# Zeros written first, and matmuls on zeros from the first microsecond, in an eight-core MoE-attention-MoE kernel

## The diff under test

GpSimd's write of `zeros` moves from the sixteenth place among the constants to the first. TensorE waits for that write alone and then begins 15 matmuls on it (13 before). The constants' counts move by one; `first_sums` waits for all 17 as before. The 14 matmuls on zeros between `x_transpose` and the sums of tile 2 go; 12 now stand behind those sums, ahead of `layer1`, and 5 more between its second and third tile. In all 32 in place of 27.

```diff
         @block.gpsimd
+            pool.memset(zeros[:], 0.0).then_inc(consts, 1)
             pool.memset(ident[:], 0.0).then_inc(consts, 1)
...
-            pool.wait_ge(consts, 1)
+            pool.wait_ge(consts, 2)
             pool.affine_select(out=ident[:], ...).then_inc(consts, 1)
-            pool.wait_ge(consts, 2)
+            pool.wait_ge(consts, 3)
             pool.affine_select(out=lower[:], ...).then_inc(consts, 1)
-            pool.memset(zeros[:], 0.0).then_inc(consts, 1)
-            pool.wait_ge(consts, 10)
+            pool.wait_ge(consts, 11)
             pool.affine_select(out=ident16[:], ...).then_inc(consts, 1)
...
         @block.tensor
-            pe.wait_ge(consts, 16)
-            warm(pe, 0, 13)
+            pe.wait_ge(consts, 1)
+            warm(pe, 0, 15)
             first_sums(pe, 0)
             first_sums(pe, 1)
             x_transpose(pe, 0)
-            warm(pe, 1, 14)
             first_sums(pe, 2)
+            warm(pe, 1, 12)
             pe.wait_ge(w1_ready[1], 2)
             layer1(pe, 0, 0)
             layer1(pe, 0, 1)
+            warm(pe, 1, 5)
             layer1(pe, 0, 2)
             layer1(pe, 0, 3)
             x_transpose(pe, 1)
```

## The computation

```python
def ffn(xf):                       # 4 experts, top 2
    scores = xf @ gate_W + gate_b  # (tokens, 4)
    weights = softmax(top_2(scores))
    h = relu(layernorm(xf @ W1[e] + b1[e]) * g1[e] + be1[e])
    y = layernorm(h @ W2[e] + b2[e]) * g2[e] + be2[e]
    return sum(weights * y of the two experts) + xf

def attn(xn):                      # gated complex linear recurrence
    q, k, v, a, g = (rmsnorm(xn) * gamma) @ (wq, wk, wv, wa, wg)
    a = sigmoid(|a|) * exp(i * angle(a))
    y = scan(y_t = a_t * y_{t-1} + k_t * v_t)
    return (q * real(y) * silu(g)) @ wo

x = x + 0.5 * ffn(layernorm(x)); x = x + attn(layernorm(x)); x = x + 0.5 * ffn(layernorm(x))
```

## The kernel as it stood

| | before |
|---|---|
| time, 3 runs | 196.26, 197.26, 198.0 us |
| profiled execution: time / span of slowest core | 197.0 / 195.3 us (core 2) |
| spans of cores 0 to 7 | 189.1, 193.8, 195.3, 193.6, 194.5, 195.0, 194.8, 194.2 us |
| mean granted TensorE clock, cores 0 to 7 | 0.995 to 0.998 |
| PE busy, share of span | 179.7 us, 92% |
| ACT / DVE / POOL busy | 149.8 / 129.7 / 71.6 us |
| matmuls on zeros, L252 | 174, 22.9 us |

### Profiler output for the unedited kernel

One profiled execution on the slowest core, in us unless ns is written; L12 is line 12 of the kernel. 1 busy time (PEld: TensorE's weight loads), 2 busy tenths in 40 slices (PEclk: granted clock), 3 DMA queues, 4 the chain that ended last, 5 costly groups with the idle time before them and its releaser, 6 DMA issues.

```text
span 195.3 us, 3021 instructions; the slowest of 8 cores (189.1 to 195.3 us)
## 1 busy us (share of the span) xinstructions
PE 179.7 (92%) x880; PEld 137.5 (70%) x889; DVE 129.7 (66%) x330; ACT 149.8 (77%) x455; POOL 71.6 (37%) x125
## 2 busy tenths in 40 slices
PE   3999899999899999999999999699998999999970
PEld 2565467686676778888887888578766688677850
DVE  1245947553687938918879489799685967068295
ACT  2512399996998879999989999954678985689960
POOL 8200008200219153369773925050500152006850
PEclk9999999999999999999999999999999999999997
DMA  5991000483000000000000000000000000000001
GB/s 135 268 261 42 0 5 4 112 214 107 0 3 2 2 0 0 5 0 0 0 0 2 3 0 0 3 0 2 0 0 0 3 0 2 0 0 3 27 27 55
DMA packets 6552, 6.28 MB, mean 32 GB/s; under 512 B 947, under 2 KB 6407, under 8 KB 6536
## 3 DMA queue, kind: packets, MB, share of 16 engines
q1 hardware_dynamic: 6432, 6.08, 11.2%
q0 software_dynamic: 96, 0.01, 0.1%
q10 hardware_dynamic: 8, 0.00, 0.0%
HBM read 5.54 MB, written 0.52 MB: 31 GB/s over the span
## 4 chain that ended last, share of the span: by engine, by line
PE 45%; ACT 20%; DVE 12%; issue 10%; DMA 4%; POOL 4%; SPq 3%; DVEq 0%; ACTq 0%; POOLq 0%
PE bank L331 14%; PE bank L284 9%; PE bank L577 6%; DMA x<-in_x 4%; PE bank L314 3%; PE bank L856 3%; PE bank L252 3%; ACT junk L505 3%; ACT hT L525 2%; PE bank L604 2%; PE bank L854 2%; SPq L981 2%; ACT junk L497 2%; DVE x L462 1%; DVE phi L655 1%
## 5 line engine op out<-in xcount | busy, mean ns | idle before, releaser
L284 PE MATMUL bank<-w,xT 128*128 128x260 f32 (+2 forms) x144 | 45.4, 457 | 1.9 <-ACT xT L483 0.9
L331 PE MATMUL bank<-w,hT 128*128 128x256 f32 x192 | 45.4, 379 | 0.5
L331 PEld LDWEIGHTS bank<-w,hT 128*128 128x128 f32 x192 | 36.5, 190 | 6.4 <-issue 1.0
L284 PEld LDWEIGHTS bank<-w,xT 128*128 128x128 f32 x144 | 26.0, 190 | 14.3 <-issue 8.4
L252 PE MATMUL bank<-zeros 128*128 128x256 bf16 x174 | 22.9, 293 | 3.2 <-POOL zeros L1010 3.2
L525 ACT ACTIVATE hT<-bank,cols 128x256 f32<-128x256 f32 x48 | 23.8, 572 | 2.4 <-PE bank L314 2.3
L252 PEld LDWEIGHTS bank<-zeros 128*128 128x128 bf16 x174 | 18.3, 105 | 7.3 <-POOL zeros L1010 3.2
L505 ACT ACTIVATE junk<-bank 128x256 bf16<-128x256 f32 x48 | 18.1, 389 | 6.6 <-PE bank L284 6.6
L428 DVE TENSOR_TENSOR shared<-bank,g2b 128x512 f32<-128x512 f32 x24 | 16.5, 687 | 9.4 <-ACT junk L497 9.3
L497 ACT ACTIVATE junk<-bank 128x256 bf16<-128x256 f32 x48 | 17.9, 383 | 2.9 <-PE bank L331 2.7
L411 DVE TENSOR_SCALAR shared<-bank,r_a 128x256 f32<-128x256 f32 x24 | 10.5, 479 | 7.9 <-ACT r_a L471 7.9
(11 more groups left out here) (171 smaller groups left out, 346.9 us busy)
## 6 DMA issues: line engine op xcount, KB each, us to landing
w<-in_L_ffn_W SPq DMA_DIRECT2D x8, 256.0 KB, 5.0
x<-in_x SPq DMA_DIRECT2D x4, 256.0 KB, 7.0
g2b<-in_L_ffn_g SPq DMA_DIRECT2D x1, 512.0 KB, 8.4
out_x<-x SPq DMA_DIRECT2D x4, 128.0 KB, 1.8
w_ar<-in_L_attn_wa SPq DMA_DIRECT2D x1, 256.0 KB, 3.7
w_ai<-in_L_attn_wa SPq DMA_DIRECT2D x1, 256.0 KB, 3.8
w_k<-in_L_attn_wk SPq DMA_DIRECT2D x1, 256.0 KB, 5.5
w_v<-in_L_attn_wv SPq DMA_DIRECT2D x1, 256.0 KB, 6.4
```

The lines of the kernel that those rows point to most:

```text
L284: m = pe.matmul(bank_of("l1", r, n)[:, 0:end - first], xT[r % 2][:, tok], w1[:, k, first:end], start=k == 0, stop=k == KT - 1, skip_group_ ...
L331: m = pe.matmul(bank[:, (e % 2) * D:(e % 2 + 1) * D], hT[r % 2][:, e, tok], w2[:, h, e * D:(e + 1) * D], start=False, stop=e % 2 == 1 and ...
```

## A guess before measuring

TensorE's pace, differing by core, was taken to bound the start. Half-pace sums plus later zeros put the third tile 1.8 to 3.6 us late; taking 2.2, 197.3 + 2.2 = 199.5 us, range 191.5 to 201.5.

## Timing with the edit

The kernel now needs 0.66% more time.

| | before | after |
|---|---|---|
| median time | 197.0 us (13 runs) | 198.42 us (13 runs) |
| ratio | | 1.0066, 95% interval 1.0036 to 1.0097 |
| profiled execution: time / span of slowest core | 197.0 / 195.3 us (core 2) | 198.11 / 196.4 us (core 0) |
| sums of tile 0 begin, over the cores | 6.08 to 6.96 us | 5.48 to 7.24 us |
| third tile of the first layer begins, over the cores | 17.29 to 21.95 us | 19.35 to 23.25 us |

The account below looks back on a forecast made before the run.

Parts of the forecast that it names:

- The start bounds the end: First layer's third tile to kernel end: an early gain reaches the end in full, but the slowest core sets the time.
- The earlier start buys at most half a microsecond and ends in a gap: Kernel start: 15 matmuls last 3.4 us, to about 4.5 us; sums then wait for W1, gaining at most half a microsecond.
- Longer early zeros and a gap hardly raise all eight cores: Kernel start: 2.96 us of zeros raised one core of eight, so 3.4 us and a gap hardly raise all.
- Sums of tile 2 at half pace end about where they ended before: Sums of tile 2 on a slow core: start 13.15 us, take 2.4 and 4.1 us, end near 19.6.
- The later zeros hold the layer: First layer: 12 zeros (1.4 to 2.7 us) and 5 (0.6 to 1.1) put third tile at 23.5 to 25.3 us.
- slower by over 1%: Whole kernel's time: the outcome band given chance 0.50, against 0.22 within 1% and 0.28 faster by over 1%.
- The other side: Kernel start: longer burst brings all eight cores to full pace, each gaining 4.4 us or more; about 191.5 us.

Follow-up runs that it names:

- later half alone: Against the kernel before: zeros still written sixteenth, 13 early matmuls; the 14 ahead of tile 2's sums replaced by 12 behind them and 5 later; 198.55 us, ratio 1.0083.
- early half alone: Against the kernel before: zeros written first and 15 early matmuls; the 14 stay ahead of tile 2's sums, no 12 or 5; 197.29 us, ratio 1.0022.

## Looking back

### Why the prediction was right in direction, and which of its terms were off

**Main cause.** The 17 matmuls on zeros that now stand behind the sums of W1 tile 2 lie in the path of the cores that run at half pace, 1.31 + 0.55 us on the slowest core, and the 14 that went from ahead of those sums had cost nothing net. With this later half of the change alone the kernel took 198.55 us against 196.97 (ratio 1.0083, 1.0048 to 1.0118); with the early half alone 197.29 us (1.0022, 0.999 to 1.0055). With the whole change but without the 17 it took 197.5 us (1.004, 1.0002 to 1.0079), a time that alone does not tell it from either side. The traces do. This is the time from the start of the transposes of x, behind every wait for a load of tiles 0 and 1, to the third tile of the layer, on the cores of the profiled executions that were still at half pace in what follows the transposes (the 14 zeros in the first two rows, the sums of tile 2 in the others):

| kernel | cores | range | mean |
|---|---|---|---|
| before | 7 | 8.49 to 9.56 us | 9.21 us |
| early half alone | 8 | 8.71 to 9.81 us | 9.38 us |
| later half alone | 7 | 9.85 to 11.44 us | 10.41 us |
| the whole change | 6 | 9.81 to 11.20 us | 10.43 us |
| the whole change without the 17 | 4 | 9.44 to 9.46 us | 9.45 us |

So the 17 cost such a core 1.0 us, and without them a wait for VectorE ends the stretch, as before. On the cores at full pace in the sums of tile 2 they cost next to nothing: the stretch took 7.54 and 7.70 us on two cores with them, 7.53 or 7.54 on four without. From the slowest core before (core 2) to the slowest after (core 0), by start times:

| step | before | after | difference |
|---|---|---|---|
| up to the end of the transposes of x | 13.15 us | 14.10 us | +0.95 |
| 14 zeros and sums of tile 2 / sums alone, at half pace | 5.71 us | 5.27 us | -0.44 |
| 12 zeros | | 1.31 us | +1.31 |
| eight layer matmuls, with the wait for VectorE | 2.84 us | 1.75 us | -1.09 |
| 5 zeros | | 0.54 us | +0.54 |
| third tile of the layer begins | 21.70 us | 22.97 us | +1.27 |

The span grew by 1.1 us and the median time by 1.4. The first line is mostly when the first loads landed in that execution: the first sums began 0.83 us later. The change need not be the reason, as with the later half of it alone, the zeros still written sixteenth, two cores began them as late as 7.46 and 7.49 us. This pair of cores is thus a poor measure of the zeros, as the 12 took no core less than this one (1.31 us, against up to 2.35); the table above is the better one.

**The start bounds the end; right.** The prediction held that an early gain or loss reaches the end in full, on the evidence of one core. In the profiled executions of all six kernels the span less the start of the third tile is 171.8 to 174.1 us, on 48 cores whose third tile begins anywhere from 16.99 to 24.33 us. The rest of the kernel varies by 2.3 us by itself, more than this change costs, so that a single core can't show 1.3 us in its span.

**The earlier start buys at most half a microsecond and ends in a gap; right in substance.** TensorE began at 1.18 instead of 3.2 us and waited 0.9 to 2.7 us for loads. On the core with the earliest loads the sums began at 5.48 us, 0.6 us before the earliest time of the kernel before; on the slowest core they began later than before, at 6.92 us.

**Longer early zeros and a gap hardly raise all eight cores; right, and cores that do rise fall back.** In the profiled execution one core had full pace in the first sums, and was back at half pace by 7.84 us, behind waits of 1.34 and 0.26 us. In the profiled executions of the three kernels with 15 early zeros seven of 24 cores were at full pace behind the wait, and all seven were back at half pace before the transposes; these seven and no others have a mean granted clock of 0.982 or less. Over all runs 96 of 256 cores of these kernels had such a clock, and 11 of 288 of the two kernels with 13 zeros from 3.2 us. The two cores that kept full pace from the first sums on, one in each profiled execution with 13 zeros, had spans of 189.1 and 188.9 us; spans under 190 us were 45 of 200 before and 5 of 80 after. The slowest of eight sets the time, so that little of this shows in it. What raises a core also differed with the same work: 2.95 us of zeros at the same place raised core 0 before and not core 7, and with 28 zeros (4.8 to 6.1 us) all eight rose. The Trainium skill, page "TensorE: Matmul & The Clock Gate", Part 1, says of the clock that "the default state is throttled, and activity releases the throttle", and that what watches the activity doesn't reset when a kernel starts. These rows fit both statements; no run here isolates the second.

**Sums of tile 2 at half pace end about where they ended before; right, but the sum put that end too late.** Before, they ended at 18.86 us on the slowest core. The forecast was 2.4 + 4.1 = 6.5 us, and an end near 19.6; measured were 5.27 us on the slowest core and 5.57 us on the three that began them at 13.04 to 13.24 us, which ended them at 18.61 to 18.82. On the slowest core the one-row matmuls took 1.99 us from start to start, not 2.4, and the four wide ones 3.28, not 4.1. Neither grew in proportion to the columns, 1.20 to 2.07 us and 2.10 to 3.78 us of busy time from 260 to 512 columns on cores at half pace throughout, and on the slowest core full pace came during the wide ones.

**The later zeros hold the layer; right, and the sum that ends here was mis-sized, mostly by the sums of tile 2.** Forecast 1.4 to 2.7 us for the 12 and 0.6 to 1.1 for the 5, and the third tile at 23.5 to 25.3 us; measured 1.31 and 0.54 us, and 22.97 us. On the five cores without an early rise it was 22.66 to 23.25 us. There the 12 took 1.31 to 2.35 us, as the pace rose before or among them, so this term about held, and the 5 always ran at full pace. On the three cores that began the sums of tile 2 where the prediction had them, the third tile began at 22.66 to 23.25 us; most of the error is that these sums ended 0.8 to 1.0 us sooner than 19.6. With only the zeros behind the sums taken out of the changed kernel, its slowest core began the third tile at 21.83 us behind a wait of 0.73 us for VectorE, as in the kernel before (0.93 us). Thus 2.2 us were forecast and 1.4 measured (197.0 to 198.42), and the half of the chance that lay on "slower by over 1%" lay one band too far: the change cost 0.66%. That the time fell inside the range says little, as the range was 10 us wide.

**The other side; its mechanism is real, its condition was not met.** The prediction named a burst that brings all eight cores to full pace, with a time of 191.5 us; core 0's 4.4 us off 197.3 are 192.9, so that 191.5 asked for more than was shown for it. With 28 in place of 15 that happened, and the kernel took 193.89 us (ratio 0.9855, 0.9794 to 0.9917) with the later zeros still in it. In its profiled execution the two slowest cores, at 192.5 and 192.3 us, are the two that went back to half pace, behind waits of 0.60 us for the first load and 1.12 us for W1; the others spanned 188.9 to 191.4 us.

What stays open: how much of the 0.66% the early half adds, as its own interval holds no change, and whether the wait behind the burst is what lets the cores fall back. That goes with it in these runs, but no run took the wait away and left the rest.

### What to carry to other kernels

Matmuls on zeros help where they fill a wait and bring the full pace before real work; placed, as here, behind the real work that ran at half pace without them, they cost their time (1.0 us) and bring nothing. Size a burst at the start by whether every core reaches full pace and by when the first load lands on the slowest core: here 3.4 us of zeros ended 0.9 to 2.7 us too soon, and 4.8 to 6.1 us were worth 1.4%. On eight cores judge by the slowest: two cores at 191.1 and 191.6 us did not help, as the others took longer. To judge a change at the start, count from an event behind the loads, whose landing moves by more than the change is worth.

### What the hardware showed that was not expected

- The clock column of a stretch read 1.00 while known matmuls ran at half pace: four sums of 256 columns took 2.08 us on a core with 1.00 recorded and 2.07 us on one with 0.50. On the second the column followed the pace from its first recorded fall on.
- TensorE can be busy from 3.2 us on and still be at half pace at 15 us. On core 2 before, it was busy throughout with zeros, one-row matmuls and sums, and became fast only within the 14 later zeros. Core 0 with the same program was fast at 6.8 us and ended 6.2 us earlier.
- A core can reach full pace in a wait and lose it soon after. With 15 early zeros and a wait behind them 96 of 256 cores had a mean granted clock of 0.982 or less, the mark of it in the profiled executions, against 11 of 288 with 13 zeros, which in the profiled executions ended as the first sums began or up to 1.3 us before. Such cores still ended sooner than the rest: median 193.5 against 195.3 us after.
- A load's landing varies more than such changes gain: the first sums, when bound by it, began between 5.48 and 8.41 us over the cores and executions.
